# A latent transformer on one core: cross-attention 3 over pairs of chunks in column tiles, the sweep's state sums head by head, and another order in the last feed-forward

### Which function is being tuned?

```python
# layer 0, cross-attention
q_prime = relu(q @ Wqf.T); k_prime = relu(k @ Wkf.T) * mask      # 16 heads, 16 -> 64 features
kv    = einsum('bhnf,bhne->bhfe', k_prime, v)                    # sums over n = 6272
k_sum = sum(k_prime, axis=n)
out   = (q_prime @ kv) / (q_prime . k_sum + 1e-8);  out @ Wo.T + bo
# layer 3, cross-attention
k = concat([ctx, x @ wk.T]);  v = concat([ctx, x @ wv.T]);  q = x @ wq.T
attn = softmax(q @ k.T / 16);  out = (attn @ v) @ wo.T
# layer 3, feed-forward
h_n = relu(x @ w1_n + b1_n);  y_n = h_n @ w2_n + b2_n            # 18 experts, 176 hidden
scores = sigmoid(x @ centroids.T) + bias;  gating = top 4 of scores, normalized
out = x + sum of the 2 shared y_n + sum over the routed ones of y_n * gating_n
```

### What does the change do?

- Cross-attention 3: two chunks at a time, the even one in output partitions 0 to 63 and the odd one in 64 to 127 (column tiles), for the scores and the weighing; transposes take 128 rows. The 13th chunk (128 rows) and the own 64 rows form one last step. Maximum and sum of the two halves are put together with small VectorE steps, and the halves of the result are added and divided in the product with `x3_fold` that replaces the transposes before the output projection.
- Sweep: 16 products for the state sums, one for each head, 64 weight columns and 17 moving columns, even heads in partitions 0 to 63 and odd ones in 64 to 127.
- Last feed-forward: the transpose of the gates goes behind pair 2 and the bias product behind pair 3, the copies of pairs 2 to 8 go from VectorE to ScalarE, and the outputs have three banks instead of two.
- `busy(pe, 2, 3)` (two filler products) ahead of four waits of the layer 2 feed-forward and five of cross-attention 0.

The signal counts of the shared semaphores follow the new number of steps, and two scratch offsets move; neither is shown.

```diff
                 ins = pe.transpose(ps[:, 7, n * T:(n + 1) * T], src[:, n * 128:(n + 1) * 128], C("ident")[0:T, 0:T])
             ins.then_inc(sem("attendedT_psum"), 1)
+            project_out(pe, s, w, piece)
+
+        def project_out(pe, s, w, piece=None):
+            k = outs.index(s)
             pe.wait_ge(sem("attendedT_ready"), k + 1)
             for n in range(KT):
...
@@ -1056,19 +1061,23 @@
                 wide_product(pe, 5, lambda k: f2_hT[:, k, :], W("f2_up"), 512).then_inc(sem("f2_ups_psum"), 1)
 
             mha_tensor(pe, 8, 8.5, meanwhile)
+            busy(pe, 2, 3)
             pe.wait_ge(sem("f2_attn_ready"), 1)
...
@@ -1243,7 +1252,7 @@
         f3_h = [scratch(1024 + 4 * T * i, 4 * T, FH).rearrange("p (i e t) -> p i e t", i=2, e=2) for i in range(2)]
         f3_pair_gates = scratch(1600, NE // 2)
         f3_sums, f3_upper = scratch(1616, D), scratch(1872, D, T)
-        f3_out = lambda n: ps[:, 5 + 2 * (n % 2), 0:D]
...
-                if n >= 2:
-                    pe.wait_ge(sem("f3_added"), since("f3_added", n - 1))
+                if n >= 3:
+                    pe.wait_ge(sem("f3_added"), since("f3_added", n - 2))
...
-                if n == 0:
-
+                if n == 2:
                     pe.wait_ge(sem("f3_gates_ready"), 1)
-                    pe.transpose(ps[0:NE, 0, 32:32 + T], f3_gates, C("ident")[0:T, 0:T]).then_inc(sem("f3_gatesT_psum"), 1)
+                    pe.transpose(ps[0:NE, 6, D:D + T], f3_gates, C("ident")[0:T, 0:T]).then_inc(sem("f3_gatesT_psum"), 1)
+                if n == 3:
                     pe.wait_ge(sem("f3_gatesT_ready"), since("f3_gatesT_ready", 1))
                     pe.matmul(bank(6, D, T), f3_gatesT, w[0:NE, 32:288], start=True, stop=True).then_inc(sem("f3_bias_psum"), 1)
...
@@ -1306,8 +1315,6 @@
 
             def copy(n):
                 dve.wait_ge(sem("f3_hidden_psum"), since("f3_hidden_psum", n + 1))
-                if n >= 2:
-                    dve.wait_ge(sem("f3_hT_psum"), since("f3_hT_psum", n - 1))
                 dve.tensor_copy(f3_hidden[n % 2], ps[:, 1 + n % 2, 0:FF]).then_inc(sem("f3_copied"), 1)
...
-            residual_vector(dve, 11, bank(6, D, T), (sem("f3_bias_psum"), since("f3_bias_psum", 1)))
             for n in range(NE // 2):
-                if n + 2 < NE // 2:
-                    copy(n + 2)
+                if n == NE // 2 - 1:
+                    residual_vector(dve, 11, bank(6, D, T), (sem("f3_bias_psum"), since("f3_bias_psum", 1)))
...
-            relu(0)
-            relu(1)
-            act.wait_ge(sem("f3_gatesT_psum"), since("f3_gatesT_psum", 1))
-            act.copy(f3_gatesT, ps[0:NE, 0, 32:32 + T]).then_inc(sem("f3_gatesT_ready"), 1)
-            for n in range(2, NE // 2):
+            def copy(n):
+                act.wait_ge(sem("f3_hidden_psum"), since("f3_hidden_psum", n + 1))
+                act.wait_ge(sem("f3_copied"), since("f3_copied", n))
+                act.wait_ge(sem("f3_hT_psum"), since("f3_hT_psum", n - 1))
+                act.copy(f3_hidden[n % 2], ps[:, 1 + n % 2, 0:FF]).then_inc(sem("f3_copied"), 1)
+
+            for n in range(NE // 2):
                 relu(n)
+                if n == 3:
+                    act.wait_ge(sem("f3_gatesT_psum"), since("f3_gatesT_psum", 1))
+                    act.copy(f3_gatesT, ps[0:NE, 6, D:D + T]).then_inc(sem("f3_gatesT_ready"), 1)
+                if n + 2 < NE // 2:
+                    copy(n + 2)
 
         STAGES[11] = (f3_tensor, f3_vector, f3_scalar, lambda pool: norm_pool(pool, 11))
...
@@ -1407,8 +1420,9 @@
 
             def add_sums(buf, start, stop):
 
-                for j in range(PAIRS):
-                    ins = pe.matmul(sums[:, 33 * j:33 * j + 33], sw_features[buf][:, 128 * j:128 * j + 128], sw_values[buf][:, j, :],
+                for h in range(NH):
+                    half = slice(FD * (h % 2), FD * (h % 2) + FD)
+                    ins = pe.matmul(sums[half, 17 * (h // 2):17 * (h // 2) + 17], sw_features[buf][:, FD * h:FD * h + FD], sw_values[buf][:, h, :],
                                     start=start, stop=stop, skip_group_check=True)
                 return ins
 
@@ -1531,9 +1545,9 @@
                     m = mask_sb[:, ds(u, 1)]
                     dve.wait_ge(sem("sw_proj_psum"), u + 1)
                     dve.wait_ge(sem("sw_added"), u + 1)
-                    dve.tensor_scalar(sw_values[s % 2][:, :, 0:32], cut(ps[0:TILE, 2, 0:D], PAIRS, 32), m, None, ALU.mult)\
+                    dve.tensor_scalar(sw_values[s % 2][:, :, 0:HD], cut(ps[0:TILE, 2, 0:D], NH, HD), m, None, ALU.mult)\
                        .then_inc(sem("sw_part"), 1)
-                    dve.tensor_copy(sw_values[s % 2][:, :, 32:33], m.unsqueeze(1).broadcast_to([TILE, PAIRS, 1]))\
+                    dve.tensor_copy(sw_values[s % 2][:, :, HD:HD + 1], m.unsqueeze(1).broadcast_to([TILE, NH, 1]))\
                        .then_inc(sem("sw_values_ready"), 1)
                     dve.wait_ge(sem("sw_key_ready"), u + 1)
                     dve.tensor_tensor(sw_key, ps[0:TILE, 2, D:2 * D], R("kv1", TILE)[:, 0:D], ALU.add).then_inc(sem("sw_part"), 1)
...
@@ -1563,11 +1577,11 @@
 
             dve.wait_ge(sem("sw_sums_zeros"), 1)
             dve.wait_ge(sem("sw_added"), NT + 2)
-            total = cut(ps[:, 6, 0:33 * PAIRS], PAIRS, 33)
+            total = cut(ps[:, 6, 0:17 * PAIRS], PAIRS, 17)
             for e in range(2):
                 half = slice(T * e, T * e + T)
...
@@ -1613,11 +1629,13 @@
                     ins = pe.matmul(ps[:, 0, o * T:(o + 1) * T], w[:, 256 * k + 128 * o:256 * k + 128 * o + 128], xnT[:, k, 0, :],
                                     start=k == 0, stop=k == KT - 1)
             ins.then_inc(sem("x0_qT_psum"), 1)
+            busy(pe, 2, 3)
             pe.wait_ge(sem("x0_qT"), 2)
...
             pe.wait_ge(sem("ctxN_in"), 16)
-            for c in range(NC + 1):
-                if c >= 2:
-                    pe.wait_ge(sem("x3_scores"), since("x3_scores", c - 1))
-                out = ps[0:T, 2 + c % 2, 0:width(c) if c < NC else T]
+            for p in range(X3_PAIRS):
+                if p >= 2:
+                    pe.wait_ge(sem("x3_scores"), since("x3_scores", p - 1))
                 for k in range(KT):
-                    keys = ctxT[:, k, span(c)] if c < NC else x3_kT[:, k, :]
-                    ins = pe.matmul(out, x3_qT[:, k, :], keys, start=k == 0, stop=k == KT - 1)
+                    for e in range(2):
+                        ins = pe.matmul(ps[rows_of(e), 2 + p % 2, :], x3_qT[:, k, :], ctxT[:, k, span(2 * p + e)],
+                                        start=k == 0, stop=k == KT - 1, skip_group_check=True)
                 ins.then_inc(sem("x3_scores_psum"), 1)
+            pe.wait_ge(sem("x3_scores"), since("x3_scores", X3_PAIRS - 1))
+            for at, n, keys in ((0, TILE, lambda k: ctxT[:, k, span(NC - 1)]), (TILE, T, lambda k: x3_kT[:, k, :])):
+                for k in range(KT):
+                    ins = pe.matmul(ps[0:T, 2 + X3_PAIRS % 2, at:at + n], x3_qT[:, k, :], keys(k), start=k == 0, stop=k == KT - 1)
+            ins.then_inc(sem("x3_scores_psum"), 1)
 
             busy(pe, 5, 6)
 
-            def turn(c):
-                pe.wait_ge(sem("x3_exp"), since("x3_exp", c + 1))
-                if c >= 2:
-                    pe.wait_ge(sem("x3_probsT"), since("x3_probsT", c - 1))
-                if c == NC:
-                    pe.transpose(ps[0:T, 4 + c % 2, 0:T], x3_own, C("ident")[0:T, 0:T]).then_inc(sem("x3_probsT_psum"), 1)
-                    return
-                for s in range(subs(c)):
-                    a = CHUNK * c + TILE * s
-                    ins = pe.transpose(ps[0:TILE, 4 + c % 2, T * s:T * s + T], S[0:T, a:a + TILE], C("ident")[0:T, 0:T])
+            def turn(p):
+                pe.wait_ge(sem("x3_exp"), since("x3_exp", p + 1))
+                if p >= 2:
+                    pe.wait_ge(sem("x3_probsT"), since("x3_probsT", p - 1))
+                b = 4 + p % 2
+                if p == X3_PAIRS:
+                    pe.transpose(ps[0:TILE, b, 0:T], x3_rest[:, 0:TILE], C("ident")[0:T, 0:T])
+                    ins = pe.transpose(ps[0:T, b, T:2 * T], x3_rest[:, TILE:TILE + T], C("ident")[0:T, 0:T])
+                else:
+                    for s in range(SUB):
+                        a = CHUNK * p + TILE * s
+                        ins = pe.transpose(ps[:, b, 128 * s:128 * s + 128], S[:, a:a + TILE], C("ident"))
                 ins.then_inc(sem("x3_probsT_psum"), 1)
 
-            def weigh(c):
-                pe.wait_ge(sem("x3_probsT"), since("x3_probsT", c + 1))
-                if c == NC:
-                    ins = pe.matmul(bank(0, D, T), x3_ownT, x3_v, start=False, stop=True)
+            def weigh(p):
+                pe.wait_ge(sem("x3_probsT"), since("x3_probsT", p + 1))
+                probsT = x2_probsT[:, p % 2, :]
+                if p == X3_PAIRS:
```

(118 more changed lines are left out.)

### What does the profiler show before the change?

The page is one execution under the profiler, slowest core; times in us unless marked ns, Lnnn a source line. Parts: engine busy times, 40 slices in busy tenths (PEclk is TensorE's granted clock), DMA queues, the critical chain, the costliest instruction groups (busy, mean ns, idle before and its releaser), DMA issues.

```text
span 1391.2 us, 19707 instructions
## 1 busy us (share of the span) xinstructions
PE 1285.5 (92%) x6201; PEld 782.2 (56%) x6246; DVE 896.0 (64%) x2121; ACT 674.8 (49%) x1413; POOL 20.2 (1%) x41
## 2 busy tenths in 40 slices
PE   8999999999789997899979999999999999988997
PEld 5666666667434444434436665656565656744454
DVE  3555555557868887434778787878787777343334
ACT  2222222222017777113668787878777787411202
POOL 0000000000100000100000000000000000000000
PEclk9999999999899998998999999999999999998998
DMA  5100100101120000873000000000000000223310
GB/s 219 31 15 15 30 15 15 30 4 61 42 76 1 1 0 2 360 283 120 0 1 1 1 1 0 0 0 0 0 0 0 0 0 16 92 90 146 134 45 3
DMA packets 11796, 64.47 MB, mean 46 GB/s; under 512 B 1376, under 2 KB 2016, under 8 KB 8160
## 3 DMA queue, kind: packets, MB, share of 16 engines
q1 hardware_dynamic: 11312, 63.08, 12.3%
q10 hardware_dynamic: 432, 0.72, 0.1%
HBM read 63.72 MB, written 0.07 MB: 46 GB/s over the span
## 4 chain that ended last, share of the span: by engine, by line
PE 75%; ACT 10%; DVE 9%; issue 4%; DMA 1%; POOL 0%; DVEq 0%; ACTq 0%; POOLq 0%; SPq 0%
PE ps L2074 10%; PE ps L1447 9%; PE ps L2040 9%; PE ps L1411 7%; PE ps L1731 6%; PE ps L2060 4%; PE ps L1457 4%; PE ps L1434 3%; ACT wide L2431 2%; ACT wide L2434 2%; PE ps L2068 2%; PE ps L2568 2%; DVE x_keys L2263 2%; PE ps L2545 2%; ACT x_keys L2438 1%
## 5 line engine op out<-in xcount | busy, mean ns | idle before, releaser
L2040 PE MATMUL ps<-keysT,row_biases_sb 128*128 128x512 f32 (+1 forms) x416 | 187.6, 574 | 0.0
L2074 PE MATMUL ps<-vals,x_probsT 128*128 128x256 f32 x784 | 186.0, 379 | 0.3 <-ACT x_probsT L2451 0.3
L2074 PEld LDWEIGHTS ps<-vals,x_probsT 128*128 128x128 f32 x784 | 147.3, 190 | 53.6 <-issue 37.5
L1447 PE MATMUL ps<-ring,S 128*128 128x512 f32 (+1 forms) x392 | 134.5, 486 | 0.0
L1498 ACT ACTIVATE S<-ps 128x512 f32<-128x512 f32 x98 | 53.2, 594 | 153.3 <-PE ps L1457 153.3
L2040 PEld LDWEIGHTS ps<-keysT,row_biases_sb 128*128 128x128 f32 x416 | 76.9, 192 | 62.6 <-issue 47.8
L1731 PE MATMUL ps<-keysT,vals 128*128 (+2 forms) x208 | 106.2, 600 | 4.4 <-DVE vals L1811 3.1
L1411 PEld LDWEIGHTS ps<-S 128*128 128x128 f32 x816 | 96.6, 194 | 18.5 <-DVE S L1536 16.2
L1534 DVE TENSOR_SCALAR S<-ps,mask_sb 128x256 f32<-128x256 f32 x49 | 23.7, 483 | 128.8 <-PE ps L1447 128.8
L2060 PE MATMUL ps<-x_keys,x_q 128*128 128x512 f32 (+1 forms) x208 | 102.0, 571 | 3.2 <-DVE S L2274 1.9
L1411 PE MATMUL ps<-S 128*128 128x33 f32 x816 | 102.2, 281 | 2.2 <-POOL sw_key_out L1591 2.2
(11 more groups left out here) (438 smaller groups left out, 1994.6 us busy)
## 6 DMA issues: line engine op xcount, KB each, us to landing
ring<-weights SPq DMA_DIRECT2D x24, 1024.0 KB, 4.9
keysT<-ctxT SPq DMA_DIRECT2D x1, 6272.0 KB, 18.7
vals<-ctxN SPq DMA_DIRECT2D x1, 6272.0 KB, 21.5
S<-ctxT SPq DMA_DIRECT2D x12, 512.0 KB, 4.0
keysT<-weights SPq DMA_DIRECT2D x6, 864.0 KB, 9.0
ring<-weights SPq DMA_DIRECT2D x6, 768.0 KB, 4.9
ring<-weights SPq DMA_DIRECT2D x2, 864.0 KB, 4.5
row_biases_sb<-row_biases SPq DMA_DIRECT2D x1, 1416.0 KB, 12.2
```

The source lines that it names most:

```text
L1447: ins = pe.matmul(ps[0:TILE, b, 0:m], sw_ctxT[ph][:, k, TILE * s:TILE * s + TILE], w[:, 512 + 768 * k + a:512 + 768 * k + a + m], start=k ...
L2040: ins = pe.matmul(ps[:, c % 3, 0:width(c)], x2_wk[:, k, :], ctxT[:, k, span(c)], start=k == 0, stop=k == KT - 1)
L2074: ins = pe.matmul(bank(6, D), x2_probsT[:, c % 2, 128 * s:128 * s + 128], ctxN[:, SUB * c + s, :], start=c == 0 and s == 0, stop=c == NC - ...
```

### What were the times without the change?

| what | value |
|---|---|
| time before, median of 3 runs (lowest to highest) | 1401.18 us (1392.04 to 1401.43) |
| the profiled execution: its own time, its span | 1393.37 us, 1391.2 us |
| PE busy | 1285.5 us (92%) |
| DVE / ACT busy | 896.0 us (64%) / 674.8 us (49%) |
| sweep, 0 to 340 us: PE busy, granted clock | 334.52 us, 1.00 |
| end of sweep and cross-attention 0, 340 to 360 us: PE busy, granted clock | 16.02 us, 0.74 |
| cross-attention 3, 1281 to 1343 us: PE busy, granted clock | 58.37 us (27.38 + 30.99), 1.00 |
| last feed-forward, 1361 to 1392 us: PE busy, granted clock | 22.98 us, 0.85 |
| state sums of the sweep (L1411), all 816 matmuls: PE busy, PE idle before them | 102.2 us, 2.2 us |

### What was predicted before the run?

TensorE was taken to bound all three places. From a level of 1398 us, -21.5 (cross-attention 3), -4 (last feed-forward), -2 (fillers) and +8 (sweep) summed to -19.5, about 1379 us, range 1336 to 1391.

### What happened to the run time?

The edit saved 4.5% of the run time.

The changed kernel took 1333.51 us (median of 4 runs, 1332.24 to 1338.5), the kernel before 1397.05 us in the same comparison. The ratio is 0.9553, 95% interval 0.9503 to 0.9603: faster by 4.5%.

The account below looks back on a forecast made before the run.

Parts of the forecast that it names:

- The failed step: Sweep state sums: same load volume in twice the instructions costs 0.1 to 0.25 us in each of 51 rounds, +8 likely.
- this outcome: Sweep: loads of the two halves run beside each other, a round takes about 1.0 us, -40 us; chance a third.
- 27.5 for the rest: Outside the sweep: cross-attention 3 at -21.5 us, last feed-forward at -4, fillers at -2.
- The case that was to end slower: Sweep: full/half array switches drain TensorE and narrow loads do not overlap; 0.9 us more a round, +46 us, about 1418.
- Cross-attention 3: Two column tiles stream at once: scores save 10 us, weighings 10.4, wider transposes about 2; net -21.5 us.
- Last feed-forward: Gates and bias behind pairs 2 and 3, copies on ScalarE: pairs run at their steady 1.96 us, -4 us.
- Fillers: Cross-attention 0 and feed-forward 2: fillers hold the clock, -2 us, or +1 if the clock falls anyway.

### Why the prediction failed on the size, though it had the direction

The forecast was 1379 us (1336 to 1391); the kernel takes 1333.5. One step of it carried nearly the whole error.

**The failed step: that loads of 64 columns follow one another in the sweep as in an attention with one column half, so that the split costs 8 us.** The sweep's state sums are bound by weight loads, which was right: a load of 128 columns took 0.106 us with 33 moving columns behind it and 0.109 with 64. Their rate was taken from a self-attention whose 32 loads of 64 columns took 1.94 us, and which writes to one half of the output partitions alone. The sweep alternates the halves with each head. There 32 loads took 1.04 us against 1.90 for the 16 wide products of before, a round of 5.80 us fell to 5.06, and the sweep ended 36.7 us earlier instead of 8 later. The forecast had named this outcome with 40 us gained and a chance of one third, and had put the other case into its sum. The term is off by 44.7 us, nearly all of the distance from 1379 to 1333.5.

**The main cause, shown.** The largest part of the gain is the alternation of the column halves in the state sums. With only the weights of each product split into its two halves, and the 33 moving columns kept, the kernel before fell from 1400.25 to 1357.84 us (0.9716, interval 0.9673 to 0.9759). With the 17 columns as well it had 1359.44 (0.972): fewer columns add nothing. With the changed kernel's own 16 products, eight of one half first and then eight of the other, a round's sums took 1.76 us instead of 1.04 and the kernel 1370.01 us instead of 1333.51, as long as with the old state sums (1372.14). The Trainium skill, TensorEngine Tiling (Array Packing), Key Properties, says that different tiles can load weights and multiply in parallel; the trace agrees, with 1.04 us for 32 loads when the halves alternate and 1.76 when they do not.

The halves do not slow each other. From start to start, loads of one half alone are 0.058 us apart; with both at work a load starts every 0.028 us on average, one every 0.056 for each half. The moving columns do not matter here: 33 instead of 17 cost 0.02 us in a round. What is not settled is whether a load of one half runs beside the load or beside the multiplication of the other; no run separates the two.

**The warning that was in the rows.** The load rate came from a place in the kernel that never alternates. The last feed-forward does alternate, but its products have 176 and 256 moving columns, and 0.075 and 0.126 us from one product to the next hide a load of 0.058; they could not tell the cases apart either. So the two cases should have had about even chances, and the range should have reached below both: the 1398 it started from, less 40 for the sweep and 27.5 for the rest, is 1330.5, under its lower end of 1336.

**The case that was to end slower: not seen.** The forecast allowed for 0.9 us more in each round, if TensorE had to run empty between full-width and half-width products and narrow loads did not overlap (about 1418 us, though its terms add up to 1416.5). Even with the products grouped by half, a round took 5.78 us against the 5.80 of before.

**Cross-attention 3: right.** Forecast: 48 score products in about 10.9 us with the remainder, six pair weighings of 2.0 us, 21.5 us saved. Three other kernels with this attention had the 48 products in 10.54 us (20.83 before); in the profiled run of the changed kernel, at a granted clock of 0.83 over them, it was 12.59. Weighings of a pair took 1.88 us, those of one chunk 1.87 before. From the first score to the residual 55.07 us became 34.42: 20.65 saved even with the slow scores. In the three other kernels it was 32.4 us, 22.7 saved.

**Last feed-forward: right in cause, a little small.** Forecast 4 us, found 5.35 (27.78 to 22.43). The wait of 2.0 us for the routing gates is gone from TensorE's waits. The two pairs behind it took 3.86 and 2.80 us before; now a pair takes 1.96, and 2.11 to 2.68 in the first and in the two that carry the gates' transpose and the bias product. The granted clock of the stage is 1.00 instead of 0.88.

**Fillers: wrong, and small.** Forecast 2 us gained. Against the kernel without fillers, the feed-forward of layer 2 gained 2.0 (11.91 to 9.87 us) and cross-attention 0 lost 1.5 (14.73 to 16.26), and without all eight the kernel took 1334.5 us, the same. The gain stands clear of the spread between the traces (9.9 to 10.3 us with fillers, 11.8 to 13.3 without), the loss does not (16.3 to 16.8 and 14.6 to 16.5). In cross-attention 0 the filler pair ahead of the first transposes stands where no wait is left to fill, and the three waits behind the others are 0.54 to 0.69 us long without them. The clock there was low with fillers too, 0.51 of full speed from 303 to 316 us, and the filler pairs took 0.85 to 1.04 us each, longer than the waits.

**The sum.** The sweep 36.7, cross-attention 3 20.65 and the last feed-forward 5.35 are 62.7 us; the medians differ by 63.5. The sweep part alone (ratio 0.972) and everything but the sweep (0.9808, 1372.14 us) multiply to 0.953, within the interval of the whole. The two profiled executions differ by 54.7 us only: from the start of cross-attention 1 to the end of cross-attention 2, which the change does not touch, the changed kernel took about 7 us longer in its profile (828.3 instead of 821.0), at a granted clock of 0.97 instead of 0.98; without the fillers the same stretch was 5 us shorter again. Whether that is chance was not tried.

### What carries over to other kernels?

Where TensorE is bound by weight loads of products with few moving columns, split 128 output partitions into two halves and let consecutive products alternate between them: the order counts, and the same products grouped by half gain nothing. Before taking a rate from a row for a new form of product, ask whether the row has the same property on which the form depends (here: does it alternate?); a row without it prices the other case. And a price with two possible values some tens of microseconds apart belongs in the range whole, with both ends.

### What did the runs show of the hardware that was not expected?

- A float32 weight load of 64 columns starts 0.058 us after one of the same half (nine in 0.60 us, of which one lasts 0.14; 32 in 1.94), one of 128 columns 0.111 us after another (16 in 1.86, one 0.19), and where the halves alternate a load starts every 0.028 us (32 in 1.01). The Trainium skill, TensorE: Matmul & The Clock Gate, "LDWEIGHTS (loading the stationary operand)", puts the time at the number of columns over 1.2, in ns; an estimate from it is 53 and 107 ns, and the first two of these rates lie 4 to 5 ns above it.
- The saving of one half depends on the order of the instructions alone. With the heads grouped by half, a round of the sweep took 5.78 us, as much as with the 128-column loads of before (5.80); with the same products alternating it took 5.06.
- Two halves that alternate keep about the rate that each has alone: 0.056 us from load to load in each, against 0.058 for a half by itself.
